# Second norm's quarters over 22 units, with three base slices interleaved by token halves

**Profiler page.** The page is one execution under the profiler, slowest core; times in us unless marked ns, Lnnn a source line. Parts: engine busy times, 40 slices in busy tenths (PEclk is TensorE's granted clock), DMA queues, the critical chain, the costliest instruction groups (busy, mean ns, idle before and its releaser), DMA issues.

```text
span 3016.5 us, 42420 instructions; the slowest of 8 cores (3006.6 to 3016.5 us)
## 1 busy us (share of the span) xinstructions
PE 2784.2 (92%) x13652; PEld 1192.0 (40%) x13652; DVE 1458.1 (48%) x2343; ACT 1297.8 (43%) x1330; POOL 126.0 (4%) x244
## 2 busy tenths in 40 slices
PE   3799999997698989898999999999999997999999
PEld 2344444442233434343333334334444454544444
DVE  6121122115888788877877786773222233312121
ACT  5200010113587888898888888992000022100000
POOL 0000000000000000000000000101001000011000
PEclk8899999998999999999999999999999998999999
DMA  8656666655112113030203010606876769496842
GB/s 255 111 107 117 112 112 116 110 98 100 25 19 38 31 27 57 1 57 1 57 1 57 2 28 1 112 1 131 180 165 139 164 173 214 127 179 139 160 117 70
DMA packets 77028, 279.94 MB, mean 93 GB/s; under 512 B 8848, under 2 KB 9104, under 8 KB 62864
## 3 DMA queue, kind: packets, MB, share of 16 engines
q0 software_dynamic: 33616, 176.24, 33.6%
q1 hardware_dynamic: 38592, 84.20, 9.4%
q10 hardware_dynamic: 4608, 16.78, 1.9%
HBM read 417.76 MB, written 33.55 MB: 150 GB/s over the span
## 4 chain that ended last, share of the span: by engine, by line
PE 60%; DVE 17%; ACT 9%; DMA 7%; issue 6%; DVEq 1%; ACTq 0%; SPq 0%; POOLq 0%
PE big L581 25%; PE big L416 14%; ACT uring L677 8%; PE big L494 6%; DVE sinv L906 5%; PE bank L508 5%; DVE tsum L871 3%; DMA xres<-xown 2%; DMA x2q<-x2scr 2%; DVE tsum L867 2%; PE big L392 2%; PE bank L394 2%; PE bank L355 2%; DVE red L879 1%; DVE sq L781 1%
## 5 line engine op out<-in xcount | busy, mean ns | idle before, releaser
L677 ACT ACTIVATE uring<-big,shift 128x1024 bf16<-128x1024 f32 (+1 forms) x1056 | 1115.2, 1100 | 206.4 <-PE big L494 164.2
L494 PE MATMUL big<-qr,KV 128*128 128x512 bf16 x2080 | 629.8, 383 | 37.9 <-ACT uring L677 30.7
L508 PE MATMUL bank<-uring,KV 128*128 128x512 bf16 x2080 | 628.3, 383 | 17.3 <-DVE qr L913 16.6
L581 PE MATMUL big<-xnT,qr 128*128 128x512 bf16 x2816 | 616.7, 379 | 1.2 <-DVE xsum L1016 1.2
L416 PE MATMUL big<-xnT,wq 128*128 128x512 bf16 x2048 | 456.7, 382 | 27.1 <-DMA wq<-wqh 16.3
L581 PEld LDWEIGHTS big<-xnT,qr 128*128 128x128 bf16 x2816 | 275.1, 98 | 331.2 <-issue 2.5
L1016 DVE TENSOR_TENSOR xsum<-big,xres 128x512 f32<-128x512 f32 x128 | 88.5, 692 | 525.5 <-DMA xres<-xown 188.8
L494 PEld LDWEIGHTS big<-qr,KV 128*128 128x128 bf16 x2080 | 173.5, 98 | 381.7 <-issue 289.1
L508 PEld LDWEIGHTS bank<-uring,KV 128*128 128x128 bf16 x2080 | 202.7, 98 | 272.3 <-issue 33.1
L416 PEld LDWEIGHTS big<-xnT,wq 128*128 128x128 bf16 x2048 | 198.1, 98 | 277.5 <-issue 52.0
L581 PE MATMUL big<-KV,qr 128*128 128x512 bf16 x1280 | 280.5, 379 | 0.0
(11 more groups left out here) (123 smaller groups left out, 1707.8 us busy)
## 6 DMA issues: line engine op xcount, KB each, us to landing
wq<-wqh POOLq DMA_DIRECT2D x32, 1024.0 KB, 8.8
xnT<-xt POOLq DMA_DIRECT2D x32, 1024.0 KB, 8.5
xnT<-woh POOLq DMA_DIRECT2D x48, 512.0 KB, 22.5
xnT<-wbh POOLq DMA_DIRECT2D x40, 512.0 KB, 25.6
qr<-xt POOLq DMA_DIRECT2D x16, 1024.0 KB, 8.7
xe<-xt POOLq DMA_DIRECT2D x16, 1024.0 KB, 8.8
xres<-xown SPq DMA_DIRECT2D x64, 256.0 KB, 7.9
x2scr<-xsum SPq DMA_DIRECT2D x64, 256.0 KB, 7.8
```

The costliest lines, as they stand in the source:

```text
L494: ins = t.matmul(to, key_tile(j), qr[:, 4096 + e * 512:4096 + (e + 1) * 512], start=True, stop=(j != e))
L508: ins = t.matmul(ppv[e % 2], value_tile(j), u_t(b, 1, i), start=(j == 0), stop=(j == e))
L581: ins = t.matmul(yps[n % NB], raw3[:, tt, c * 128:(c + 1) * 128], ws[s % 3][:, c * 512:(c + 1) * 512], start=(c == 0), stop=(c == 31 and s ...
L677: s.activation(u_t(b, len(tiles)), big[b % 2][:, 0:n], AF.Exp, bias=shift[:], scale=SCALE).then_inc(a_exp, 1)
```

**Starting point.**

| what | value |
|---|---|
| median of 3 runs | 3020.01 us (3016.03 to 3063.62) |
| profiled execution | 3018.03 us, span 3016.5 us |
| TensorE busy | 2784.2 us, 92% |
| VectorE, ScalarE busy | 1458.1 us, 48%; 1297.8 us, 43% |
| share of TensorE in the chain that ended last | 60% |
| the products of all 128 units (line 581), share of that chain | 25% |

**Reference program.**

```python
x = x + attention(layernorm(x))            # 32 heads over one shared key and value head, causal; ends in @ wo
y = layernorm(x)                           # the second norm
w = top-2 softmax weights of y @ W_router.T            # 8 experts
h = einsum('td,erd->ter', y, lora_A)                   # rank 16 each
x = x + y @ W_base.T + b_base + 2 * einsum('ter,eor,te->to', h, lora_B, w)
# x: [8192, 4096] f32;  wo, W_base: [4096, 4096]
```

**Patch.** Slices 8, 9 and 10 go by token halves, in place of 8 and 9. The turning of the quarters begins at unit 54 in place of 56: 16 quarters ahead of units 54 to 63, 16 ahead of units 64 to 75. Router and expert transpose of a tile follow one and two units behind its last quarter. As three slices are open at a time, the bias has three buffers in place of two; the third is the place of the attention's mask, doubled in size. The bias of slice n is loaded ahead of its weights.

```diff
-         + [(s, tt) for half in (LOW, HIGH) for s in (8, 9) for tt in half]
-         + [(s, tt) for s in range(10, 16) for tt in range(8)])
+         + [(s, tt) for half in (LOW, HIGH) for s in (8, 9, 10) for tt in half]
+         + [(s, tt) for s in range(11, 16) for tt in range(8)])
...
-NORM_UNIT = UNIT_OF[(6, 4)]
+QUARTER_UNIT = [UNIT_OF[(7, 3)] - 1 + (10 * k) // 16 for k in range(16)] + [
+    UNIT_OF[(8, 0)] + (3 * k) // 4 for k in range(16)]
+QUARTERS_AT = {n: [k for k in range(32) if QUARTER_UNIT[k] == n] for n in QUARTER_UNIT}
+ROUTER_AT = {QUARTER_UNIT[4 * tt + 3] + 1: tt for tt in range(8)}
+EXPERT_AT = {QUARTER_UNIT[4 * tt + 3] + 2: tt for tt in range(8)}
...
-        diagneg = left(held, "diagneg", [128, 512], BF16)
+        masks = left(held, "masks", [128, 1024], BF16)
+        diagneg = masks[:, 0:512]
...
-        biasb = [right(p4, f"biasb{i}", [128, 512], F32) for i in range(2)]
+        biasb = [right(p4, f"biasb{i}", [128, 512], F32) for i in range(2)] + [masks[:].bitcast(F32)]
...
                 for n, (s, tt) in enumerate(UNITS):
-                    i = n - NORM_UNIT
-                    if 0 <= i < 16:
-                        quarter(2 * i)
-                        quarter(2 * i + 1)
-                    if 2 <= i < 18 and i % 2 == 0:
-                        router(i // 2 - 1)
-                    if 2 <= i < 18 and i % 2 == 1:
-                        expert_transpose(i // 2 - 1)
+                    for k in QUARTERS_AT.get(n, ()):
+                        quarter(k)
+                    if n in ROUTER_AT:
+                        router(ROUTER_AT[n])
+                    if n in EXPERT_AT:
+                        expert_transpose(EXPERT_AT[n])
...
                 for n in range(3, 16):
                     g.wait_ge(p_y, FINAL_UNIT[n - 3] + 1)
-                    if n >= 12:
-                        g.wait_ge(d_y, FINAL_UNIT[n - 4] + 1)
-                        load_bias(n - 2)
+                    if n >= 11:
+                        g.wait_ge(d_y, FINAL_UNIT[n - 3] + 1)
+                        load_bias(n)
                     load_slice(n)
```

More of the change, by code:

```diff
@@ L300, in build_nc @@
             c_wra, c_lb = sem("c_wra"), sem("c_lb")
-            c_bias = [sem(f"c_bias{i}") for i in range(2)]
+            c_bias = [sem(f"c_bias{i}") for i in range(3)]
             p_y, d_y, d_bs, d_xb = sem("p_y"), sem("d_y"), sem("d_bs"), sem("d_xb")
@@ L998, in dve @@
                 for n, (s, tt) in enumerate(UNITS):
[L999 to L1004, removed]
+                    for k in QUARTERS_AT.get(n, ()):
+                        copy_quarter(k)
+                    if n in ROUTER_AT:
+                        route(ROUTER_AT[n])
                     v.wait_ge(c_res[n % 2], 16 * (n // 2 + 1))
                     if s >= 8:
-                        v.wait_ge(c_bias[s % 2], 16 * ((s - 8) // 2 + 1))
-                        v.tensor_tensor(xres[n % 2][:], xres[n % 2][:], biasb[s % 2][:],
+                        v.wait_ge(c_bias[s % 3], 16 * ((s - 8) // 3 + 1))
+                        v.tensor_tensor(xres[n % 2][:], xres[n % 2][:], biasb[s % 3][:],
                                         OP.add).then_inc(d_xb, 1)
@@ L1064, in load_bias @@
                 def load_bias(n):
-                    g.dma_start(biasb[n % 2][:],
+                    g.dma_start(biasb[n % 3][:],
                                 bbase[0:1, (n - 8) * 512:(n - 7) * 512].partition_broadcast(128)).then_inc(
-                        c_bias[n % 2], 16)
+                        c_bias[n % 3], 16)
                 g.wait_ge(c_xo[3], 16)
@@ L1093, in pool @@
                 load_bias(9)
+                load_bias(10)
                 load_slice(2)
```

**Predicted.** TensorE was taken to set the end where the change acts: 23 us of waits plus 5 us of slow clock, 28 us at most, less 12 us remaining, gives 16 us saved, from 3018 to 3002 us; range 2992 to 3016 us.

**After the run.** The kernel needs nearly the same time, 0.23% less.

The changed kernel took 3014.20 us (median of 11 runs) against 3019.22 us (11 runs). The ratio of the runs is 0.9977, 95% interval 0.9966 to 0.9987: about 7 us saved. Run again on two other chips, the change gave 0.9973 (0.9960 to 0.9986) and 0.9971 (0.9960 to 0.9983). The profiled execution took 3010.3 us.

A forecast was written before the change was run, and what follows sets the result against it.

The forecast's parts named there:

- the forecast's 10 us: Where quarters are turned between products: TensorE's waits for normalised quarters remain at about 10 us, in place of 23.
- its sums for units 60 to 71: Units 60 to 71: DMA time estimated at 117 us against TensorE's 108 before, 104 against 102 after.
- the slow clock: Where quarters are turned: router products at the lower clock cost some 5 us more; a part of this remains.
- that nothing takes the saving back: Behind the change: the 16 us saved are kept whole, as TensorE has no idle time there.
- The feared case: Unit 72 on: third slice lands late, later slices follow closer, TensorE waits some 35 us on weights; time 3035 us.

**Why the forecast was right in the middle and missed the total.**

The time was forecast 16 us lower, at 3002 us; it came out about 7 us lower by the ratio, 3014.20 us measured and 3010.3 in the profiled execution. The main cause: where the quarters are turned, units 54 to 79, the slowest core gained 13.9 us, and at the start of the units it lost 4.9 us of this again, for which the forecast had no term. Another 1.3 us come from a later start of the first unit, so that the spans of the two profiles are 7.7 us apart. The measured time still lies in the range of 2992 to 3016 us, but this range reached nearly up to the time before.

- **Main cause of the gain: shorter waits for the quarters, which are read back beside weight slices.** TensorE's waits for normalised quarters on the slowest core fell from 23.2 to 10.2 us, as forecast (23 to about 10). That the loads of the slices cause these waits is shown: in the kernel before with the loads of slices 9 and 10 cut to an eighth (most of their weights left stale), the waits vanished, the longest landing of a quarter fell from 17.5 to 6.4 us, and that kernel took 2993.9 us, against 3020.3 us or more for the kernel before beside it. The two-buffer chain of load, norm and transpose is not the limit. What in the change brought the waits down, the fewer quarters per unit, the earlier start or the third open slice, no run separates. And the forecast's 10 us hit by some luck: its sums for units 60 to 71, 117 us of DMA against 108 of TensorE before and 104 against 102 after, leave 9 and 2 us of DMA over, which gives neither the 23 us of waits before nor the 10 after. The page "Perfetto Trace Analysis" of the Trainium skill, section "Optimization Strategy", says that where the most-contended engine changes over a kernel, interleaving such regimes may help; the trace agrees, as the waits fell by 13 us with the same bytes moved.
- **Term mis-sized: the slow clock.** Its loss was put at 5 us before and 2 after. Against the 212.7 us that units 54 to 79 take when nothing waits, the slowest core lost 29.6 us (23.2 idle, 6.4 at the lower clock) before and 15.7 (10.5 and 5.2) after. Halving the waits left most of the clock's loss: the window 2500 to 2550 us was granted 0.91 before and 0.90 after. So the middle gave 13.9 us, not 16.
- **The step that failed: that nothing takes the saving back.** It holds for what follows (units 80 to 127 take 341.9 us in both profiles), but the sum looked only behind the change. Ahead of it, in units 0 to 15, the slowest core took 117.0 us in place of 112.1. The DMA engines are full there for about 80 us, the residuals land after up to 22.7 us, and TensorE waits 4.2 us in place of 1.2 us for sums that need them. With the biases, router weights and LoRA matrix loaded some 16 to 24 units later, units 0 to 15 took 110.7 us on every core and the changed kernel 3010.45 us, against 3013.85 us beside it on the same chip; its lagging cores ended 4.4 us earlier on average. The same clearing is worth nothing that can be measured to the kernel before (0.9997, interval 0.9986 to 1.0008). So the spread quarters alone are worth an estimated 0.9959 / 0.9997 = 0.9962, or 11 to 12 us (the two ratios are from different chips, and each is known to within 3 to 4 us), and the start takes about 4 of them.
- **What in the change slows the start is in large part the third bias load.** It is the one load that the change adds there. Moved away, the ratios were 0.9957 and 0.9963 against 0.9973 (another chip) and 0.9971 (the chip of 0.9963) with it in place; added alone to the kernel before, 1.0010 (0.9998 to 1.0022). Each of these differences, 2 to 5 us, lies within its intervals, but the mean end of the lagging cores, taken over all runs, tells them apart: it was 7.9 and 8.1 us earlier than in the kernel before with the load in place, 10.8 and 10.9 us with it moved, and 1.5 us later with the load as the only change. So the load costs some 1.5 to 3 us; what takes the rest of the 4 stays open. It adds to a stretch that is already at its limit: a lagging core took 116 to 117 us for these units without that load as well, in the kernel before too. The 4.9 us between the two profiles are therefore in part chance.
- **The metric sees the lagging core.** One core of each pair of neighbours begins the first sum of the units 2 to 8 us behind the other, and in the changed kernel's profile only these cores lost time in units 0 to 15. The leading core 1 fell from 3008.2 to 2990.0 us, more than was forecast, and the lagging core 3 from 3016.5 to 3008.8 us. The forecast took the rows of the slowest core, but said nothing of how the change would fall on the two.
- **The feared case did not come.** The third base slice, needed eight units earlier, had landed by 2574 us and its first product began at 2601 us.

**What to carry to other kernels.**

When a change adds a buffer, look at where its first load is issued: here a 256 KB load put into a stretch where the DMA engines were already full (share 0.98, landings above two unit times) cost some 1.5 to 3 us, as it delayed other loads, far from the place that the change is about. A run with the suspected competitor's bytes cut away gives the price of a stretch without waits (here 212.7 us), and that is the bound to forecast from. Read the profile of a leading and of a lagging core, as a saving on the leading one does not lower the time of the slowest. And look at several executions before a few us are put down to a change: the same loads at the start cost the slowest core 1 us in one profile and 5 to 6 us in two others.

**What the runs showed of the hardware.**

Of the neighbours 0 and 1, 2 and 3, 4 and 5, 6 and 7 one lags, and which one changes between executions; in the two profiles the gaps are 6 to 8 us before and 8 to 16 us after. Over all runs that count, the mean gap was 6.0 to 6.9 us in the kernel before and 9.0 to 12.1 us in the changed one; with the full DMA stretch at the start cleared it was 7.2 us. That the two compete for memory is an inference, as in no run here one of them stood idle. "HBM Reference" of the Trainium skill, section "Specifications (TRN2)", says that the two cores of a domain share its bandwidth; the lag in pairs agrees with it, and no row here shows where that bandwidth ends.

A stall of some 3 us is followed by products at the lower clock: on the slowest core of the changed kernel units 0 to 15 are 6.3 us longer than the 110.7 that they take without a wait, of which 4.2 are idle; the window 2140 to 2150 us, in which the 3.0 us wait ended, was granted 0.83, a mean of the levels 1.2 and 2.4 GHz.
